# A token block's rank matmuls ahead of the fourth linear tile of the block before it

**Trace summary.** The page is one execution under the profiler, slowest core; times in us unless marked ns, Lnnn a source line. Parts: engine busy times, 40 slices in busy tenths (PEclk is TensorE's granted clock), DMA queues, the critical chain, the costliest instruction groups (busy, mean ns, idle before and its releaser), DMA issues. The chain is left out here.

```text
span 456.2 us, 6746 instructions
## 1 busy us (share of the span) xinstructions
PE 447.9 (98%) x2006; PEld 362.6 (79%) x2006; DVE 406.4 (89%) x623; ACT 308.0 (68%) x539; POOL 342.0 (75%) x277
## 2 busy tenths in 40 slices
PE   7999999999999999999999999999999999999997
PEld 5877878878888888886788888888888777787875
DVE  3799999989999899999999899999999979787641
ACT  5567687666666776775676666797887889696310
POOL 3539999869999987998998889998998998231100
PEclk8899999999999999999999999999999999999999
DMA  8574643441000002000000140001000001111112
GB/s 300 193 238 138 223 142 102 176 181 50 1 1 0 1 2 92 2 0 2 0 0 2 34 164 0 1 1 61 33 1 2 0 1 43 50 48 46 46 63 77
DMA packets 11316, 28.73 MB, mean 63 GB/s; under 512 B 1264, under 2 KB 1648, under 8 KB 10000
## 3 DMA queue, kind: packets, MB, share of 16 engines
q1 hardware_dynamic: 11136, 28.04, 17.5%
q10 hardware_dynamic: 144, 0.26, 0.2%
HBM read 24.10 MB, written 4.19 MB: 62 GB/s over the span
## 5 line engine op out<-in xcount | busy, mean ns | idle before, releaser
L468 PE MATMUL psum<-mixed,wgu 128*128 128x512 f32 x896 | 247.5, 394 | 0.3 <-DVE wd L1048 0.2
L978 DVE SCALAR_TENSOR_TENSOR acc<-psum,kc,acc 128x512 f32<-128x512 f32 x336 | 233.8, 742 | 2.1 <-ACT acc L649 1.2
L468 PEld LDWEIGHTS psum<-mixed,wgu 128*128 128x128 f32 x896 | 166.4, 188 | 40.0 <-DVE resid L989 2.3
L887 POOL TENSOR_TENSOR resid<-resid,part 128x512 f32<-128x512 f32 x112 | 145.7, 1300 | 2.3 <-ACT part L661 1.9
L480 PE MATMUL psum<-hid,wd 128*128 128x512 f32 x448 | 137.1, 391 | 0.0
L649 ACT ACTIVATE acc<-psum,kc 128x512 f32<-128x512 f32 x112 | 76.4, 683 | 60.4 <-PE psum L468 45.0
L869 POOL TENSOR_TENSOR acc<-acc 128x512 f32<-128x512 f32 x56 | 74.7, 1334 | 40.2 <-ACT acc L641 38.6
L480 PEld LDWEIGHTS psum<-hid,wd 128*128 128x128 f32 x448 | 83.9, 188 | 19.0 <-DVE acc L978 1.0
L989 DVE SCALAR_TENSOR_TENSOR resid<-psum,kc,resid 128x512 f32<-128x512 f32 x112 | 82.7, 741 | 0.0
L661 ACT ACTIVATE part<-psum,kc 128x512 f32<-128x512 f32 x112 | 75.9, 679 | 0.1
L875 POOL TENSOR_TENSOR hid<-acc,hid 128x512 fp32r<-128x512 f32 x56 | 73.1, 1306 | 1.5 <-ACT hid L654 1.5
(11 more groups left out here) (114 smaller groups left out, 378.5 us busy)
## 6 DMA issues: line engine op xcount, KB each, us to landing
load<-codes SPq DMA_DIRECT2D x22, 256.0 KB, 3.3
resid<-codes SPq DMA_DIRECT2D x20, 256.0 KB, 3.1
load<-x_rows SPq DMA_DIRECT2D x4, 1024.0 KB, 6.1
resid<-x_phase SPq DMA_DIRECT2D x4, 1024.0 KB, 6.0
out<-acc SPq DMA_DIRECT2D x16, 256.0 KB, 2.0
load<-lora_a SPq DMA_DIRECT2D x1, 1024.0 KB, 4.8
load<-lora_b SPq DMA_DIRECT2D x1, 1024.0 KB, 5.1
kx<-k_raw SPq DMA_DIRECT2D x3, 256.0 KB, 5.8
```

The lines of the kernel that those rows point to most:

```text
L468: last = pe.matmul(t, wgu_v[:, it, kind, g, :], mixed_v[:, tb % 2, half, g, :], start=(half == 0), stop=(half == 1))
L887: pool.tensor_tensor(r, r, part[:, n % 3, :].rearrange("p (b o) -> p b o", b=BB), ALU.add).then_inc(added, 1)
L978: dve.scalar_tensor_tensor(a, bank(name, u, g), sgu[:, u % IT, kind, g:g + 1], a, ALU.mult, ALU.add).then_inc(freed["dve"], 1)
```

**Timings so far.**

| | us |
|---|---|
| median of 3 runs (lowest to highest) | 457.72 (457.36 to 458.32) |
| the profiled execution's own time | 458.0 |
| its span in the trace | 456.2 |
| TensorE busy in the span | 447.9 (98%) |
| VectorE busy | 406.4 (89%) |
| ScalarE busy | 308.0 (68%) |
| GpSimd busy | 342.0 (75%) |

**Task.**

```python
x = x + _L0_ffn_ref(_L0_cond_ref(x, ...), ...)
x = x + _L1_ffn_ref(_L1_cond_ref(x, ...), ...)

def _L1_cond_ref(x, c, weight, c_weight, bias):
    out = lax.conv_general_dilated(x, weight, padding=[(4, 4)], feature_group_count=4, ...)
    return out + ctx[:, :, None] + bias[None, :, None]

def _L1_ffn_ref(x, gate, kernel, bias, lora_A, lora_B, lora_A_shared, lora_B_shared):
    base_out = jnp.matmul(x, kernel) + bias
    Ax = jnp.einsum('bri,bti->btr', A_eff, x_flat)
    delta_flat = jnp.einsum('bor,btr->bto', B_eff, Ax)
    Ax_s = jnp.einsum('ri,bti->btr', lora_A_shared, x_flat)
    delta_flat = delta_flat + jnp.einsum('or,btr->bto', lora_B_shared, Ax_s)
    return base_out + delta_flat
```

**Change tried.** In the list of tiles of one step, `ax` is now appended before `lin` instead of after it. Both fall in the same step only where `tb` is 1, 2 or 3: there the order on TensorE was `lin(tb-1, 3)`, `ax(tb)`, and becomes `ax(tb)`, `lin(tb-1, 3)`; the two tiles also exchange their banks. The step of `ax(0)` has no linear tile, so nothing moves there. The loops of the other engines are unchanged.

```diff
     if v in LORA_B_AT:
         out.append((("lora_b", LORA_B_AT.index(v)), "dve2"))
+    if v >= AX_AT and (v - AX_AT) % C == 0 and (v - AX_AT) // C < TB:
+        out.append((("ax", (v - AX_AT) // C), "ax"))
     if 0 <= v - LIN_AT < TB * C:
         out.append((("lin", *divmod(v - LIN_AT, C)), "lin"))
-    if v >= AX_AT and (v - AX_AT) % C == 0 and (v - AX_AT) // C < TB:
-        out.append((("ax", (v - AX_AT) // C), "ax"))
     return out
```

**Outcome.** The kernel now needs 2.5% more time.

| | before | after |
|---|---|---|
| median, us | 457.96 | 469.66 |
| lowest to highest, us | 457.18 to 458.36 | 466.83 to 470.31 |
| ratio to before, 95% interval | | 1.0253 [1.0233, 1.0273] |
| profiled execution, own time / span, us | 458.0 / 456.2 | 469.3 / 467.5 |
| TensorE busy, us | 447.9 (98%) | 452.0 (97%) |

The kernel became 11.7 us slower. The forecast was 466.3 us, between 465.0 and 468.4, so the measured time lies above the range. The number of instructions (6746) is the same.

What follows compares the result with a forecast made beforehand. TensorE was taken to bound the kernel; stalls of 2.7 + 2.7 + 3.8 less 0.55 us gave 8.7, taken as 8.6 because small gaps partly overlap weight loads, so 466.3 us, between 465.0 and 468.4.

Steps and rivals of the forecast that it cites:

- TensorE asks for an operand that VectorE has not finished: Before the rank matmuls at the three block boundaries: TensorE waits for L1033, new stalls of 2.7, 2.7 and 3.8 us that add.
- old gaps: In the last block: the 0.25 us gap at the rank matmuls and 0.30 us wait at L562 vanish, giving back 0.55 us.
- a lower clock after the stalls: On TensorE after stalls of this length: a lower granted clock might add a microsecond or two, left as room.
- Why the operand is late: On VectorE: L1033 comes a fixed time after the preceding linear tile, which VectorE finishes first; stalls of 2.7, 2.7, 3.8 us.
- The rank values later on VectorE: At the other boundaries: rank values come later on VectorE, behind one more finish, counted as 0 to 0.2 us.
- The other side: Operand's chain runs ahead while TensorE works: no stall, 0.55 us gained, 457.2 us; chance within 0.2% 0.02, faster 0.01.

**Why the prediction was wrong, though its stalls came as forecast.**

**What was forecast.** 466.3 us, at most 468.4; measured were 469.66 us. Most of the loss is the stalls of TensorE, 8.3 us, where 8.6 was forecast; the rest, 3.7 us in the profiled execution, is its granted clock, which the forecast had at nothing in its sum.

**Main cause: TensorE asks for an operand that VectorE has not finished (right).** The forecast said that in the order of before the fourth linear tile covered the time until the last lower part of the convolution's output (L1033) is written, and that without the cover TensorE stalls for 2.7, 2.7 and 3.8 us, of which 0.55 us replaces old gaps. In the trace of after, the 12 rank matmuls of a block (L542) wait 2.53, 2.53 and 3.67 us for L1033, and start to start the new waiting is +2.70, +2.68 and +3.41 us, less 0.47 us at the next tile: 8.3 us. With only the third swap made, that stall was 4.52 us start to start, as long as in the full change: they add, as forecast. With the stalls filled with matmuls that nobody reads the kernel took 466.26 us, the forecast's own sum within 0.1 us. That is in part luck: from the first boundary to the end its trace is 8.3 us longer than that of before, and the forecast had 8.6.

**The step that failed: no price for the clock in the sum.** The forecast put a lower clock after the stalls down as room for "a microsecond or two" in the range, 2.1 us up to its upper end, and as nothing in the time, and gave no row for either. In the trace of after, the 12 rank matmuls of block 3 ran at 0.50 of the clock and took 5.19 us instead of 2.82, those of block 1 ran at 0.66 and took 4.07 instead of 2.72: 2.37 + 1.35 = 3.7 us. With TensorE kept busy in the same stalls all three groups ran at 1.00, in 2.84 to 2.87 us, and the kernel took 3.4 us less than the changed one. So the clock fell because TensorE stood still, and not through what the other engines did. The Trainium skill, "TensorE: Matmul & The Clock Gate", section "What's actually happening", has two rates only, half and full, and half after idleness. The trace agrees: the group of block 3 ran at 0.50, and that of block 1 at 0.50 at first and then at 1.00, with 0.66 as the mean. By the section "Back-to-back issue gap" of the same page of the Trainium skill, a matmul of 512 columns takes an estimated 512 ÷ 1.2 GHz = 0.427 us at the lower rate; the trace has 5.19 / 12 = 0.43 us.

**Why the operand is late (half right).** The forecast blamed one thing: VectorE first finishes the linear tile of the step before (L1075). With just the three such finishes ahead of the rank matmuls moved behind the operand, the waits were still 2.36, 2.12 and 1.85 us and the kernel took 467.0 us. At the third boundary VectorE was then held at the convolution turn before, which an earlier finish had let through late. With all 16 finishes one step later, the changed order had no wait at the second and third boundary. At the first, 2.36 us stayed: there ScalarE, in part behind GpSimd, came without a pause from the work before, and began the upper part of the operand (L712) 0.5 us after VectorE had handed over its input. The kernel with all 16 finishes moved took 460.5 us. With no finish moved, ScalarE had waited only 0.20 us for VectorE ahead of that boundary, so VectorE's order could hardly account for more than that of this stall. In the Trainium skill, "PSUM — Partial Sum Buffer", section "Engine vs sequencer instructions", the queues of VectorE and ScalarE are called strict FIFO; the trace agrees: with the three finishes moved, the last convolution turn was over by 435.4 us, and VectorE took it up at 437.69, once it was through with the turn before.

**The rank values later on VectorE (right).** Up to 0.2 us was set aside for them. The three matmuls that read them (L562) waited at none of the three boundaries after the change, and the wait of 0.30 us in block 3 was gone.

**The other side.** The way to "not slower" was that the operand's chain ran ahead while TensorE had other work. In the kernel as it stands it does not. Even when VectorE was reordered so that it does at two of three boundaries, the changed order (460.5 us) stayed above the old one with the same VectorE (457.1 us). Of these 3.4 us the stall that was left explains 1.9. What the changed order would take with all three stalls gone was not measured.

**What stays open.** Whether the clock falls after a given stall was not the same each time: after 2.53 us of waiting it fell at the first boundary and not at the second of one execution, and with 2.36 us it fell in one kernel (three finishes moved; 12 matmuls in 4.38 us) and not in another (all 16 moved; 2.84 us). What decides it there was not separated. That fits the spread of the changed kernel: the execution of 466.83 us had a mean clock of 0.995, the other five, 469.3 to 470.3 us, had 0.984 to 0.989. That ScalarE sets the stall at the first boundary was read from traces and not tested by a change to ScalarE or GpSimd.

**What to carry to other kernels.**

Before a consumer is moved ahead of an independent tile, read when its operand is written: if the producer's engine follows TensorE by one tile through its program order, the tile in between is the cover, and taking it away costs the whole difference at every boundary. Price a new wait of TensorE as long as those seen here (2.4 to 3.7 us) twice, once for the wait and once for what comes behind it at half clock (here 0 to 2.4 us for each wait), and put it into the sum, not only into the range. A late producer was not cured here by moving three instructions out of its way, since its lag was the state of a whole ordered stream; and where a second engine of the chain had no idle time, as ScalarE at the first boundary, mending the first one gained almost nothing (0.17 us of 2.53).

**What the runs showed of the hardware.**

The granted clock fell to 0.50 for a whole group of 5.19 us after TensorE had waited 3.67 us, with full clock again in the tile behind it; after a wait of 3.66 us in another kernel such a group had a mean of 0.62 and took 4.30 us. It stayed at 1.00 in every such group when matmuls that nobody reads filled the wait. It can also fall after the wait is over: behind a wait of 2.36 us the first 1.25 us of the group had a mean of 0.76, and the next 2 us ran at 0.50. Waits of 2.4 to 2.5 us sometimes had this effect and sometimes not; after waits of 2.12 and 1.85 us the groups took 2.83 us each, at 1.00.
